# Softmax rows of a channel attention: two scaled by a diagonal in their transposition, one moved to ScalarE, turns and copies reordered

## The edit

Rows 0 and 2 are no longer normalized ahead of their transposition: ScalarE writes a diagonal of the row's reciprocals (identity times reciprocal, 128 x 128), and turns 0 and 2, which transpose these rows, become float32 matmuls by that diagonal. Row 7 is normalized on ScalarE, row 3 on GpSimd, none on VectorE. The turns go in the order 0, 2, 1, 3, 4, and so on; the maximum of row 2 moves ahead of the first reciprocal, the copy of turn 1 ahead of the maximum of row 7, the copy of turn 0 ahead of the exponential of row 5. Of the unused matmuls, 8 after the scores and 2 after the second group of values go, and 3 come between turns 2 and 1.

```diff
-NORM_ON_DVE = (3, 7)
+SCALED_IN_TURN = (0, 2)
+NORM_ON_ACT = 7
+TURN_ORDER = (0, 2, 1, 3, 4, 5, 6, 7)
+        diag = at(204640, "diag", [P, 2, P])
@@ pe_channel_turn
-            rows = 4 * pair + 3 + b
-            on_dve = sum(n < rows for n in NORM_ON_DVE)
-            need(pe, s_n1_dve, on_dve)
-            pe.wait_ge(s_n1_pool, rows - on_dve)
-            if u >= 3:
-                turned(pe, u - 3)
+            scaled = pair == 0 and b == 0
+            if scaled:
+                pe.wait_ge(s_diag, 2)
+            else:
+                pe.wait_ge(s_n1_pool, 2 if pair == 0 else 5 - b)
+                if pair == 1 and b == 1:
+                    pe.wait_ge(s_n1_act, 1)
+            at_turn = TURN_ORDER.index(u)
+            if at_turn >= 3:
+                turned(pe, TURN_ORDER[at_turn - 3])
             for k in range(4):
                 m, n = 2 * half + k // 2, 2 * pair + k % 2
-                mm = pe.transpose(b_t1[u % 3][:, k * P:(k + 1) * P], pr[:, b, n, m * P:(m + 1) * P], ident[:, :])
+                to, frm = turn_bank(u)[:, k * P:(k + 1) * P], pr[:, b, n, m * P:(m + 1) * P]
+                if scaled:
+                    mm = pe.matmul(to, frm, diag[:, n, :], start=True, stop=True)
+                else:
+                    mm = pe.transpose(to, frm, ident[:, :])
@@ pe_channel
             pe_channel_scores(pe, 3)
-            pe_keep_clock(pe, b_t1[0], 8)
-            for u in range(4):
-                pe_channel_turn(pe, u)
+            pe_channel_turn(pe, 0)
+            pe_channel_turn(pe, 2)
+            pe.wait_ge(s_e1, 4)
+            pe_keep_clock(pe, b_t1[2], 3)
+            pe_channel_turn(pe, 1)
+            pe_channel_turn(pe, 3)
             pe_channel_values(pe, 0)
             pe_channel_values(pe, 1)
-            pe_keep_clock(pe, b_t1[0], 2)
@@ ScalarE
+        def act_channel_diagonal(act, t):
+            act.wait_ge(s_r1, t + 1)
+            act.activation(diag[:, t // 2, :], ident[:, :], ACT.Copy, scale=rc1[:, t:t + 1]).then_inc(s_diag, 1)
+
+        def act_channel_norm(act, t):
+            act.wait_ge(s_r1, t + 1)
+            act.activation(pr[:, t % 2, t // 2, :], pr[:, t % 2, t // 2, :], ACT.Copy, scale=rc1[:, t:t + 1]).then_inc(s_n1_act, 1)
...
-            for t in range(6):
-                act_channel_exp(act, t)
+            act_channel_exp(act, 0)
+            act_channel_exp(act, 1)
+            act_channel_exp(act, 2)
+            act_channel_diagonal(act, 0)
+            act_channel_diagonal(act, 2)
+            act_channel_exp(act, 3)
+            act_channel_exp(act, 4)
+            act_channel_copy(act, 0)
+            act_channel_exp(act, 5)
             act_channel_exp(act, 6)
-            act_channel_copy(act, 0)
+            act_channel_copy(act, 2)
             act_channel_exp(act, 7)
-            act_channel_copy(act, 2)
+            act_channel_norm(act, NORM_ON_ACT)
             act_channel_copy(act, 4)
             act_channel_copy(act, 6)
@@ VectorE
             dve_channel_max(dve, 1)
+            dve_channel_max(dve, 2)
             dve_channel_reciprocal(dve, 0)
-            dve_channel_max(dve, 2)
             dve_channel_reciprocal(dve, 1)
...
             dve_channel_max(dve, 5)
-            channel_norm(dve, 3)
             dve_channel_reciprocal(dve, 4)
             dve_channel_max(dve, 6)
+            dve_channel_copy(dve, 1)
             dve_channel_reciprocal(dve, 5)
             dve_channel_max(dve, 7)
             dve_channel_reciprocal(dve, 6)
-            dve_channel_copy(dve, 1)
+            dve_channel_copy(dve, 3)
             dve_channel_reciprocal(dve, 7)
-            channel_norm(dve, 7)
-            dve_channel_copy(dve, 3)
             dve_channel_copy(dve, 5)
@@ GpSimd
-                if t not in NORM_ON_DVE:
+                if t not in SCALED_IN_TURN + (NORM_ON_ACT,):
                     channel_norm(pool, t)
```

More of the change, by code:

```diff
@@ L220, in build_program @@
         s_qShi, s_qSlo, s_vT = sem("s_qShi"), sem("s_qSlo"), sem("s_vT")
-        s_s1, s_m1, s_e1, s_r1, s_n1_dve, s_n1_pool, s_t1, s_p1_act, s_p1_dve, s_v1 = (
-            sem(f"s_{n}") for n in ("s1", "m1", "e1", "r1", "n1_dve", "n1_pool", "t1", "p1_act", "p1_dve", "v1"))
+        s_s1, s_m1, s_e1, s_r1, s_diag, s_n1_act, s_n1_pool, s_t1, s_p1_act, s_p1_dve, s_v1 = (
+            sem(f"s_{n}") for n in ("s1", "m1", "e1", "r1", "diag", "n1_act", "n1_pool", "t1", "p1_act", "p1_dve", "v1"))
         s_tx4, s_x3, s_x4f, s_x4hi, s_x4lo, s_y, s_ysc, s_sc, s_route, s_rexp, s_h, s_hval, s_th4, s_hshi, s_hslo, s_lhi, s_llo, s_o4, s_y4, s_out = (
@@ L729, in turned, with turn_bank @@
             eng.wait_ge((s_p1_act, s_p1_dve)[u % 2], u // 2 + 1)
+        def turn_bank(u):
+            return b_t1[TURN_ORDER.index(u) % 3]
         def pe_channel_turn(pe, u):
             pair, half, b = u // 4, u // 2 % 2, u % 2
-            rows = 4 * pair + 3 + b
-            on_dve = sum(n < rows for n in NORM_ON_DVE)
-            need(pe, s_n1_dve, on_dve)
-            pe.wait_ge(s_n1_pool, rows - on_dve)
-            if u >= 3:
-                turned(pe, u - 3)
+            scaled = pair == 0 and b == 0
[8 more added lines that the diff above has]
+                turned(pe, TURN_ORDER[at_turn - 3])
             for k in range(4):
                 m, n = 2 * half + k // 2, 2 * pair + k % 2
-                mm = pe.transpose(b_t1[u % 3][:, k * P:(k + 1) * P], pr[:, b, n, m * P:(m + 1) * P], ident[:, :])
+                to, frm = turn_bank(u)[:, k * P:(k + 1) * P], pr[:, b, n, m * P:(m + 1) * P]
[3 more added lines that the diff above has]
+                    mm = pe.transpose(to, frm, ident[:, :])
             mm.then_inc(s_t1, 1)
@@ L997, in act_channel_exp @@
             act.wait_ge(s_m1, t + 1)
-            to = b_s1[t][:, :] if t in NORM_ON_DVE else pr[:, t % 2, t // 2, :]
-            act.activation(to, b_s1[t][:, :], ACT.Exp, bias=nm1[:, t:t + 1],
+            act.activation(pr[:, t % 2, t // 2, :], b_s1[t][:, :], ACT.Exp, bias=nm1[:, t:t + 1],
                            accum_out=sm1[:, t:t + 1]).then_inc(s_e1, 1)
+        def act_channel_diagonal(act, t):
[4 more added lines that the diff above has]
+            act.activation(pr[:, t % 2, t // 2, :], pr[:, t % 2, t // 2, :], ACT.Copy, scale=rc1[:, t:t + 1]).then_inc(s_n1_act, 1)
         def act_channel_copy(act, u):
-            act.wait_ge(s_t1, u + 1)
-            act.activation(pmT[:, u, :], b_t1[u % 3][:, :], ACT.Copy).then_inc(s_p1_act, 1)
+            act.wait_ge(s_t1, TURN_ORDER.index(u) + 1)
+            act.activation(pmT[:, u, :], turn_bank(u)[:, :], ACT.Copy).then_inc(s_p1_act, 1)
         def act_channel(act):
@@ L1287, in dve_channel_reciprocal, with channel_norm @@
             dve.reciprocal(rc1[:, t:t + 1], sm1[:, t:t + 1]).then_inc(s_r1, 1)
-        def channel_norm(eng, t):
-            eng.wait_ge(s_r1, t + 1)
+        def channel_norm(pool, t):
+            pool.wait_ge(s_r1, t + 1)
             row = pr[:, t % 2, t // 2, :]
[L1293 to L1297, removed]
+            pool.tensor_tensor(row, row, rc1[:, t:t + 1].to_broadcast([P, D]), ALU.mult).then_inc(s_n1_pool, 1)
         def dve_channel_copy(dve, u):
-            dve.wait_ge(s_t1, u + 1)
-            dve.tensor_copy(pmT[:, u, :], b_t1[u % 3][:, :]).then_inc(s_p1_dve, 1)
+            dve.wait_ge(s_t1, TURN_ORDER.index(u) + 1)
+            dve.tensor_copy(pmT[:, u, :], turn_bank(u)[:, :]).then_inc(s_p1_dve, 1)
         def dve_channel(dve):
```

## What the kernel has to compute

```python
x = x + _L0_xattn_ref(_layernorm(x), ctx, ...)     # attention, 32 heads
x = x + _L0_ffn_ref(_layernorm(x), ...)            # 4-bit gated FFN
x = x + _L1_xattn_ref(ctx, _layernorm(x), ctx)     # the change is in this stage
x = x + _L1_ffn_ref(_layernorm(x), ...)            # linear layer and routed LoRA

def _L1_xattn_ref(k, q, v):                        # each (batch, 64, 512)
    scores = jnp.einsum('bcn,bcm->bnm', k, q) / jnp.sqrt(64.0)
    attn = jax.nn.softmax(scores, axis=-1)         # 512 x 512 for each batch
    out = jnp.einsum('bnm,bcm->bcn', attn, v)
    return out
```

## Where the time went without the edit

| | before |
|---|---|
| time, median of 3 runs | 193.77 us (193.55 to 194.08) |
| profiled execution, its own time | 195.13 us |
| its span, slowest core (core 1) | 193.6 us |
| spans of the 8 cores | 189.9 to 193.6 us |
| PE / DVE / ACT / POOL busy, share of the span | 89% / 67% / 53% / 44% |
| channel stage, first score matmul to last value matmul | 158.97 to 176.1 us |
| PE busy from 163.6 to 170.4 us | 5.23 of 6.80 us |
| granted TensorE clock from 159.0 to 176.2 us | 1.00 |

### One profiled run, no edit

One profiled execution on the slowest core, in us unless ns is written; L12 is line 12 of the kernel. 1 busy time (PEld: TensorE's weight loads), 2 busy tenths in 40 slices (PEclk: granted clock), 3 DMA queues, 4 the chain that ended last, 5 costly groups with the idle time before them and its releaser, 6 DMA issues.

```text
span 193.6 us, 3474 instructions; the slowest of 8 cores (189.9 to 193.6 us)
## 1 busy us (share of the span) xinstructions
PE 172.9 (89%) x955; PEld 133.8 (69%) x955; DVE 130.6 (67%) x201; ACT 102.9 (53%) x273; POOL 84.9 (44%) x102
## 2 busy tenths in 40 slices
PE   5529997989999999999998979989899989889993
PEld 6318985946958778587694535868788867666772
DVE  0366467298879598895955697799998347834331
ACT  0372866865987858678465342145265815820310
POOL 1100493635362454713258840783017079896000
PEclk9975999999999999999999999999999999999999
DMA  4899988665996969869798950753009300000001
GB/s 138 259 304 322 309 237 279 229 226 118 301 337 209 365 179 337 333 179 305 256 335 236 354 174 0 256 184 94 0 0 345 142 5 0 2 0 5 0 0 54
DMA packets 11349, 35.84 MB, mean 185 GB/s; under 512 B 2186, under 2 KB 3164, under 8 KB 10946
## 3 DMA queue, kind: packets, MB, share of 16 engines
q1 hardware_dynamic: 9218, 27.16, 42.5%
q0 software_dynamic: 2112, 8.46, 14.2%
HBM read 35.22 MB, written 0.39 MB: 184 GB/s over the span
## 4 chain that ended last, share of the span: by engine, by line
PE 49%; DVE 14%; issue 14%; DMA 9%; POOL 6%; ACT 5%; DVEq 1%; SPq 1%; POOLq 0%; ACTq 0%
PE bank L497 9%; PE bank L561 7%; PE bank L510 6%; DMA ring<-wo 5%; PE bank L664 4%; DMA ring<-wq 4%; PE bank L463 3%; DVE gu_early L346 2%; PE bank L627 2%; PE bank L722 2%; PE bank L742 2%; PE bank L754 2%; PE bank L552 1%; POOL rms L1389 1%; PE bank L833 1%
## 5 line engine op out<-in xcount | busy, mean ns | idle before, releaser
L561 PE MATMUL bank<-ring,aoT 128*128 128x512 f32 x64 | 29.7, 597 | 1.5 <-DVE aoT L857 0.9
L497 PE MATMUL bank<-wq,kvT 128*128 128x512 f32 x96 | 26.4, 428 | 4.7 <-DVE kvT L1049 4.7
L510 PE MATMUL bank<-wkv,kvT 128*128 128x256 f32 x192 | 25.5, 289 | 0.4 <-DVE wkv L272 0.4
L497 PEld LDWEIGHTS bank<-wq,kvT 128*128 128x128 f32 x96 | 19.1, 206 | 9.5 <-issue 5.5
L510 PEld LDWEIGHTS bank<-wkv,kvT 128*128 128x128 f32 x192 | 24.2, 193 | 1.0 <-issue 0.6
L272 DVE TENSOR_TENSOR wq<-ring,wq 128x1024 fp32r<-128x1024 f32 x16 | 19.5, 1218 | 6.8 <-ACT wq L268 6.8
L561 PEld LDWEIGHTS bank<-ring,aoT 128*128 128x128 f32 x64 | 11.3, 190 | 13.0 <-issue 12.9
L463 PE MATMUL bank<-ident 128*128 128x128 f32 x108 | 17.0, 305 | 2.9 <-POOL idx_raw L1366 1.9
L268 ACT ACTIVATE wq<-ring 128x1024 fp32r<-128x1024 f32 x16 | 16.9, 1065 | 3.7 <-DMA ring<-wq 3.7
L463 PEld LDWEIGHTS bank<-ident 128*128 128x128 f32 x108 | 14.9, 213 | 5.6 <-issue 5.6
L369 POOL TENSOR_TENSOR lora_w_lo<-lora_raw,lora_w_hi 128x512 fp32r<-128x512 f32 x12 | 15.9, 1363 | 2.4 <-ACT lora_w_hi L359 2.4
(11 more groups left out here) (170 smaller groups left out, 352.2 us busy)
## 6 DMA issues: line engine op xcount, KB each, us to landing
ring<-wq SPq DMA_DIRECT2D x16, 512.0 KB, 8.2
ring<-wo SPq DMA_DIRECT2D x16, 512.0 KB, 7.2
ring<-wkv SPq DMA_DIRECT2D x8, 512.0 KB, 7.5
lora_raw<-ldown SPq DMA_DIRECT2D x1, 1024.0 KB, 6.1
lora_raw<-worgT SPq DMA_DIRECT2D x1, 1024.0 KB, 6.9
lora_raw<-lup SPq DMA_DIRECT2D x1, 1024.0 KB, 8.9
packed<-gu_q SPq DMA_DIRECT2D x2, 344.0 KB, 9.1
xacc<-x SPq DMA_DIRECT2D x1, 256.0 KB, 3.3
```

The costliest lines, as they stand in the source:

```text
L497: mm = pe.matmul(query_bank(j)[:, :], kvT[:, l, kt, 1:3, :], wq[:, j % 2, r, kt, :], start=(kt == 0 and n == 0), stop=(kt == KT - 1 and n ...
L510: mm = pe.matmul(b_kv[:, b * 256:(b + 1) * 256], kvT[:, l, kt, 2 * b:2 * b + 2, :], wkv[:, r, kt, :], start=(kt == 0 and n == 0), stop=(kt ...
L561: mm = pe.matmul(b_res[:, :], aoT[j % 2][:, h, :, :], piece_raw(kind, j)[:, (h % 2) * D:(h % 2 + 1) * D], start=False, stop=(j == UNITS - ...
```

## A guess before measuring

A relay of VectorE, ScalarE and TensorE was taken to set the end; 0.64 us of unused matmuls plus 0.25 us made 0.9, of which 0.8 counted: 193.77 - 0.8 = 193.0 us, range 192.3 to 194.0.

## Measured

Change in run time: -0.44%.

The changed kernel took 193.40 us against 194.22 us before, medians of 20 runs each; the ratio is 0.9956 (95% interval 0.9939 to 0.9973), that is 0.85 us less, between 0.5 and 1.2 us. (Executions in which one die ran at a lower clock are left out of the ratio, here and in the experiments.)

The account below looks back on a forecast made before the run.

Parts of the forecast that it names:

- a relay of VectorE, ScalarE and TensorE: Where the change acts, these three engines in turn set the end; the second group of values started at 170.44 us.
- The two unused matmuls between the second values and the last turns: On the path between second values and last four turns; removing them was said to save 0.64 us for certain.
- The copy of turn 3 earlier by 0.27 us: In VectorE's queue: this copy was to start near 169.35 us instead of 169.62.
- the second values by 0.25 us: Second group of values, just after VectorE's copy of turn 3: to start 0.25 us sooner than 170.44 us.
- The copy of turn 1: On VectorE after turn 1 ends at 167.4 us: to start at 167.5 us against 167.62 before, no loss.
- The scaled turns cost what unused matmuls cost: Turns 0 and 2 on TensorE: 16 records at 0.124 us, about 2.0 us, against 1.98 us of unused matmuls removed.
- The second diagonal: On ScalarE, for row 2: ready near 164.1 us, its exponential starting some 0.3 us sooner than 162.89 us.
- The way to a slower end: Scaled matmuls at 213 ns instead of 124 ns add 1.4 us, giving 194.3 us; slower by over 0.3%: chance 0.14.
- Row 7 on ScalarE and row 6 on GpSimd in time: Before the last turns: ready near 170.9 and 170.6 us, ahead of the turns needing them at about 171.3.
- GpSimd's LoRA subtractions later, without harm: On GpSimd: these subtractions end 1.5 us later, still ahead of their use.
- Nothing lost behind the stage: After the last layer norm's statistics: no loss was named; of 0.9 us gained at that norm, 0.8 was counted.
- small gaps: Allowance in the sum: gaps that open, so that 0.8 of the 0.9 us gain was counted.

## Afterwards

### Why the prediction was right, and where its terms were off

The forecast was 193.0 us with a gain of 0.8 us; the kernel took 193.40 us and gained 0.85 us (ratio 0.9956, 0.9939 to 0.9973). The direction held, and so did the mechanism of the gain, a relay of VectorE, ScalarE and TensorE made shorter and two unused matmuls taken out behind it. The total came out right in part by luck: one term was far too small, and two were too large or left out. Below, the stage is the time from the first score matmul to the statistics of the last layer norm, and the tail the time from these to the first update of the output.

The main cause of the gain is one link in VectorE's queue. Before, the copy of turn 3, on which the second group of values waits, stood behind the reciprocal and the scaling of softmax row 7. Moving that scaling to ScalarE and the copy ahead of the reciprocal, alone, in the kernel before, shortened the stage from 17.24 to 16.42 us. The second cause is the loss of two unused matmuls between the second values and the last turns, 0.50 us. These two edits alone gave a stage of 15.92 us, the whole change 15.86 us; and with the link undone in the changed kernel the kernel took 1.0123 times the time of before. Which half of the link counts, the scaling on ScalarE or the place of the copy, no run separates.

- **The two unused matmuls between the second values and the last turns, predicted 0.64 us.** With them put back into the changed kernel the stage took 0.50 us longer. 0.64 us was their share in the chain, which also holds the change-over to the next group; the turns behind them took 1.91 us in the chain with them and 2.05 us without.
- **The copy of turn 3 earlier by 0.27 us, the second values by 0.25 us.** This is the mis-sized term: the copy came 0.87 us and the values 0.88 us earlier. The copy of turn 1 came 0.21 us earlier in the stage, where 0.12 us was forecast. From it to the copy of turn 3 the prediction has 1.85 us (167.5 to 169.35) and 1.34 us were measured. The 1.85 us are about what the whole durations give (a copy and a maximum of 0.69 us and two reciprocals of 0.16 us, 1.70 us) with gaps between them, while the records of one engine overlap: the starts are 0.61, 0.07, 0.59 and 0.07 us apart. The Trainium skill, "Perfetto Trace Analysis", section "DVE / Act Engine Instruction", says that an instruction's record ends only when its writes are acknowledged, while the next may begin fetching its data once the first has finished executing. The trace agrees: a copy of 0.69 us is followed by a start after 0.61 us.
- **The scaled turns cost what unused matmuls cost, 16 records in about 2.0 us.** Right: 2.02 us. The second diagonal was forecast for 5.1 us into the stage, and the first scaled turn started at 5.20 us. The way to a slower end, scaled matmuls at the 213 ns of their weight loads, did not happen (126 ns for each record).
- **Row 7 on ScalarE and row 6 on GpSimd in time.** Right: they ended 11.74 and 11.38 us into the stage (forecast 11.9 and 11.6), and the last turns began at 11.63 us, the one that needs row 7 about 0.5 us later. The margin is thin.
- **GpSimd's LoRA subtractions later, without harm.** Right: they end 1.2 us later counted from the stage's start (forecast 1.5), and with one more already satisfied wait in VectorE's and in ScalarE's queue, which leaves GpSimd's work where it was, the tail was back at 14.27 us.
- **Nothing lost behind the stage: missed.** The prediction had only "small gaps" of 0.1 us. The tail grew by 0.35 us. In every trace one fixed place in VectorE's stream, record 443, is issued late where that can be seen. The change made the stream four records shorter, so that this place fell on the maximum of the routing scores, for which the chain waits. One more satisfied wait ahead of it took the tail back from 14.63 to 14.27 us.

So the relay gave 0.88 instead of 0.25 us, the unused matmuls 0.50 instead of 0.64 us, and the tail took 0.35 us where 0.1 was allowed: 1.03 us in the traces, against 0.8. An error of 0.63 us one way and errors of 0.14 and 0.25 us the other way largely cancelled. The diagonals, which give the change its name, do nothing for the time as built: with rows 0 and 2 scaled on GpSimd and transposed plainly, eight unused matmuls ahead of the turns in place of the three between them, and the rest of the change kept, the stage took 15.81 us and the ratio to the kernel before was 0.9957 (0.9927 to 0.9986). The changed kernel keeps three unused matmuls between the scaled turns and turn 1, which starts at 165.37 us although its last row is ready at 164.81 us; whether the diagonals pay without them was not tried.

### What to carry to other kernels

Look in each engine's queue for an instruction that another engine waits for and that stands behind a wait it does not need; here moving one scaling and one copy (0.82 us of the stage) was worth more than all new arithmetic. Cost a run of short instructions on one engine by the distance of their starts, not by the sum of their durations. When a stage's gain in the trace is larger than the gain in time, compare the part behind it instruction by instruction, and if an instruction is late on all cores alike with nothing to wait for, shift the queue by one satisfied wait and look again.

### What the runs showed of the hardware

- Record 443 of VectorE and of ScalarE (counted from 0, with the semaphore records) is issued late wherever the traces can show it, by about 0.35 us on VectorE and 0.28 us on ScalarE. On VectorE it was the maximum of the routing scores with the change and in the run without diagonals (start 0.42 us after its wait record instead of 0.06, on every core); on ScalarE the first conversion of the stage (0.34 instead of 0.06 us). With one more satisfied wait ahead of them both delays vanished from the path. In the kernel before it was a wait of VectorE's that lasted longer anyway. The Trainium skill, "Runtime: NRT & Kernel Launch", section "Instruction fetch mechanics", says that an engine's instruction memory is refilled in blocks of 256 instructions by a DMA queue of the engine's own, at a cost that is mostly hidden. The trace fits in part: instruction packets of 8 KB run on queue 14, and the last of them on core 2 starts at 181.66 us, 0.7 us after the late maximum at 180.97 us; but here the cost was not hidden. The packet also moves with the place: with one more wait in the queue the last one starts at 178.53 us on core 6, 2.6 us ahead of the same maximum at 181.16 us. That the refill causes the delay is inferred, not shown.
- One pause of 2.04 us of TensorE within a busy stage was followed on seven of eight cores by a stretch at a granted clock near 0.5, and there the stage took 1.3 to 1.5 us longer than on the eighth, whose clock stayed at 1.00. The pauses in this stage of the kernels before and after, up to 0.85 us, left it at 1.00.
